# Computing only the chosen experts of a second mixture, by sorting token rows through DRAM

### What is the reference?

```python
scores = jax.nn.softmax(flat @ router_w.T + router_bias, axis=-1)
topk_scores, topk_idx = jax.lax.top_k(scores, TOPK)          # TOPK = 4 of E = 32
topk_scores = topk_scores / jnp.clip(topk_scores.sum(axis=-1, keepdims=True), 1e-12, None)
h = jax.nn.silu(jnp.einsum('nd,ehd->neh', flat, gate_w)) * jnp.einsum('nd,ehd->neh', flat, up_w)
expert_out = jnp.einsum('neh,edh->ned', h, down_w)
sel = jnp.take_along_axis(expert_out, topk_idx[:, :, None], axis=1)
out = (sel * topk_scores[:, :, None]).sum(axis=1)
out = out + jax.nn.silu(flat @ sgate_w.T) * (flat @ sup_w.T) @ sdown_w.T
```

### What does the change do?

The normalised rows of all tokens are kept in SBUF (GpSimd copies them in the second norm phase). The routing of layer 2 becomes `ranking_phase`: it also computes, for every token and each of its 4 choices, a slot in a list sorted by expert, each expert's part padded to whole tiles of 128 rows, separately for two halves of 16 token tiles. While it runs, 2 x 12,288 rows of 512 bytes in DRAM are set to zero. `experts_phase` replaces `moe_phase`. GpSimd writes the rows to their slots with 128 indirect DMAs of 128 rows; meanwhile the shared expert runs in plain f32 over 32 units. Then 192 tiles of sorted rows (96 for each half, padding included) go through in 48 quads of 4: load, transpose, gate and up with the tile's expert's weights, silu, product, transpose, down, store. Weights of all 32 experts are resident and are addressed by registers that TensorE loads. At last 128 indirect DMAs fetch the results back, up to 8 token tiles ahead of the sum that VectorE makes after its quads.

```diff
--- before.py
+++ after.py
+            def _(pool):
+                if distances:
+                    return
+                pool.sem_inc(rows_kept, 1)
...
+class Plan:
+
+
+
+    TOPK, HALVES = 4, 2
+
+    def __init__(self, nc, ctx, d, gate_all):
+        def sb(name, shape, dt=F32):
+            return ctx.enter_context(nc.sbuf_tensor("plan_" + name, shape, dt))
+
+        self.NTH = d.NT // self.HALVES
+        self.TILES = self.NTH * self.TOPK + d.E1
+        assert self.TILES <= P and self.TILES % 16 == 0
+        self.slots = sb("slots", [P, self.TOPK, d.NT], U32)
+        self.weight = sb("weight", [P, d.NT, self.TOPK])
+        self.expert = sb("expert", [1, self.HALVES * self.TILES], I32)
+        rows = self.TILES * P
+        self.x_rows = [nc.dram_tensor(f"expert_x{h}", (rows, P), F32, kind="Internal").ap() for h in range(self.HALVES)]
+        self.y_rows = [nc.dram_tensor(f"expert_y{h}", (rows, P), F32, kind="Internal").ap() for h in range(self.HALVES)]
...
+def ranking_phase(nc, core, d, plan, scores):
...
+            @block.sync
+            def _(sp):
+                sp.wait_ge(zeroed, 1)
+                for h in range(HV):
+                    view = plan.x_rows[h].rearrange("(q p r) c -> q p r c", p=P, r=8)
+                    for q in range(TILES // 8):
+                        sp.dma_start(view[q], zeros[:]).then_inc(cleared, 16)
+                sp.wait_ge(cleared, 16 * HV * (TILES // 8))
...
+                half = NE // 2
+                for c in range(2):
+                    e = slice(c * half, (c + 1) * half)
+                    out = flat(rank_ps[:, e, :])
+                    pe.matmul(out, from_lane[:], flat(member[:, e, :]), start=True, stop=False)
+                    pe.matmul(out, every[:], flat(members[:, e, :]), start=False, stop=True).then_inc(ranked, 1)
...
+                for k in range(K):
+                    also(dve.tensor_tensor(hit[:, k], num, where_f[:, :, k].unsqueeze(1).to_broadcast([P, NE, NT]),
+                                           ALU.is_equal))
+                dve.wait_ge(step, n[0])
+                also(dve.tensor_tensor(some[:], hit[:, 0], hit[:, 1], ALU.add))
+                done(dve.tensor_tensor(member[:], hit[:, 2], hit[:, 3], ALU.add))
+                done(dve.tensor_tensor(member[:], member[:], some[:], ALU.add))
+                dve.tensor_tensor_scan(flat(members[:]), flat(going[:]), flat(member[:]), 0.0, ALU.mult,
+                                       ALU.add).then_inc(members_ready, 1)
...
+                done(dve.tensor_scalar(tiles_i[:], count_ps[:], P / 2 - 0.5, 1.0 / P, ALU.add, ALU.mult))
+                done(dve.tensor_copy(tiles[:], tiles_i[:]))
...
+                done(dve.tensor_tensor(member[:].rearrange("p e (h n) -> p h e n", h=HV),
+                                       rank_ps[:].rearrange("p e (h n) -> p h e n", h=HV),
+                                       first[:].unsqueeze(3).to_broadcast([P, HV, NE, NTH]), ALU.add))
+                for k in range(K):
+                    also(dve.tensor_tensor(hit[:, k], hit[:, k], member[:], ALU.mult))
+                dve.wait_ge(step, n[0])
+                for k in range(K):
+                    also(dve.tensor_reduce(slot_f[:, k, :], hit[:, k].rearrange("p e n -> p n e"), AX.X, ALU.add))
+                dve.wait_ge(step, n[0])
+                done(dve.tensor_copy(plan.slots[:], slot_f[:]))
+                dve.wait_ge(owner_turned, 2)
+                done(dve.tensor_copy(plan.expert[:].rearrange("o (h t) -> o h t", h=HV), owner_ps[:, :, 0:TILES]))
...
+def experts_phase(nc, core, d, plan, gate_all, up_all, down_all):
+
+    NE, K, HV, NTH, TILES = d.E1, plan.TOPK, plan.HALVES, plan.NTH, plan.TILES
+    G, TB = d.B, d.TB
+    N = TB * P
+    SH = gate_all.shape[0] - NE
+    UNITS = G * SH
+    Q, RING = 4, 4
+    QUADS = HV * TILES // Q
...
+    PER_HALF = TILES // Q
+    KEEP = 8
...
+        def quads(eng, step):
+
+
+            for c in range(-1, RING + 2):
+                step(0, c)
+            with eng.Fori(0, QUADS // RING - 2) as k:
+                for c in range(RING + 2, 2 * RING + 2):
+                    step(k, c)
+            for c in range(RING + 2, 2 * RING + 2):
+                step(QUADS // RING - 2, c)
+
+        def exists(k, c):
+            if not isinstance(k, int):
+                return True
+            return 0 <= k * RING + c < QUADS
...
+            @block.sync
...
+                def rows(tensors, j):
+                    h, q = j // PER_HALF, j % PER_HALF
+                    return tensors[h].rearrange("(t p) c -> p t c", p=P)[:, q * Q:(q + 1) * Q, :]
+
+                AHEAD = RING - 1
+                for j in range(-AHEAD, QUADS):
+                    i = j + AHEAD
+                    if i < QUADS:
+                        if i % PER_HALF == 0:
+                            sp.wait_ge(scattered[i // PER_HALF], 16 * NTH * K)
+                        if i >= RING:
+                            sp.wait_ge(x_turned, i - RING + 1)
+                        sp.dma_start(x_in[:, i % RING], rows(plan.x_rows, i)).then_inc(x_loaded[i % RING], 16)
+                    if j >= 0:
+                        sp.wait_ge(y_kept, j + 1)
+                        sp.dma_start(rows(plan.y_rows, j), y_out[:, j % RING]).then_inc(y_stored[j % RING], 16)
+                for b in range(RING):
+                    sp.wait_ge(y_stored[b], 16 * (QUADS // RING))
+
+            @block.gpsimd
+            def _(pool):
+                for h in range(HV):
+                    for n in range(h * NTH, (h + 1) * NTH):
+                        for k in range(K):
+                            pool.indirect_dma_start(
+                                plan.x_rows[h], bass.IndirectOffsetOnAxis(ap=plan.slots[:, k, n:n + 1], axis=0),
+                                core.attn[:, n, :], None).then_inc(scattered[h], 16)
+                for h in range(HV):
+                    for b in range(RING):
+                        pool.wait_ge(y_stored[b], 16 * (PER_HALF // RING) * (h + 1))
+                    for n in range(h * NTH, (h + 1) * NTH):
+                        if n >= KEEP:
+                            pool.wait_ge(combined, (n - KEEP) // TB + 1)
+                        for k in range(K):
+                            pool.indirect_dma_start(
+                                got[:, n % KEEP, k, :], None, plan.y_rows[h],
+                                bass.IndirectOffsetOnAxis(ap=plan.slots[:, k, n:n + 1], axis=0)
+                            ).then_inc(fetched[n % KEEP], 16)
...
+                def shared_wide(u):
+                    g, e = u // SH, u % SH
+                    if u >= 2:
+                        pe.wait_ge(s_h, u - 1)
+                    x = core.xnT[:, g * N:(g + 1) * N]
+                    pe.matmul(wide_ps[:, u % 2, 0:N], shared[0][:, e, :], x, start=True, stop=True).then_inc(s_gate, 1)
+                    pe.matmul(wide_ps[:, u % 2, N:2 * N], shared[1][:, e, :], x, start=True, stop=True).then_inc(s_up, 1)
+
+                def shared_down(u):
+                    g, e = u // SH, u % SH
+                    pe.wait_ge(s_h, u + 1)
+                    if e == 0 and g >= 2:
+                        pe.wait_ge(s_added, g - 1)
+                    for t in range(TB):
+                        op = pe.matmul(y_ps[:, g % 2, t, :], hT[:, u % 2, t, :], shared[2][:, e, :], start=(e == 0 and t == 0),
+                                       stop=(e == SH - 1 and t == TB - 1))
+                    op.then_inc(s_down, 1)
...
+                def owners(k, c):
+                    return nc.values_load_multi_w_load_instructions(
+                        plan.expert[0:1, bass.ds((k * RING + c) * Q, Q)], [pe.engine], min_val=0, max_val=NE - 1)[1]
+
+                def turn_x(k, c):
+                    j = k * RING + c
+                    pe.wait_ge(x_loaded[c % RING], (k + c // RING + 1) * 16)
+                    if exists(k, c - 1):
+                        pe.wait_ge(xT_kept, j)
+                    for q in range(Q):
+                        op = pe.transpose(xT_ps[:, q, :], x_in[:, c % RING, q, :], core.ident[:])
+                    op.then_inc(x_turned, 1)
+
+                def gate_up(k, c):
+                    j = k * RING + c
+                    mine = owners(k, c)
+                    pe.wait_ge(xT_kept, j + 1)
+                    if exists(k, c - 2):
+                        pe.wait_ge(h_done, j - 1)
+                    for q in range(Q):
+                        op = pe.matmul(wide_ps[:, c % 2, q * 2 * P:(q + 1) * 2 * P], xT[:, c % 2, q, :],
+                                       gate_up_w[:, bass.ds(mine[q], 1), :].rearrange("p o c -> p (o c)"),
+                                       start=True, stop=True)
+                    op.then_inc(both_done, 1)
+
+                def turn_h(k, c):
+                    j = k * RING + c
+                    pe.wait_ge(h_done, j + 1)
+                    if exists(k, c - 1):
```

(222 more changed lines are left out.)

103 lines of the change are left out of this document (added).

### Where does the old version spend its time?

One profiled execution on the slowest core, in us unless ns is written; L12 is line 12 of the kernel. 1 busy time (PEld: TensorE's weight loads), 2 busy tenths in 40 slices (PEclk: granted clock), 3 DMA queues, 4 the chain that ended last, 5 costly groups with the idle time before them and its releaser, 6 DMA issues. The chain is left out here.

```text
span 4131.1 us, 64467 instructions
## 1 busy us (share of the span) xinstructions
PE 3502.9 (85%) x16791; PEld 2283.0 (55%) x16791; DVE 3183.7 (77%) x4661; ACT 2261.6 (55%) x4223; POOL 1417.4 (34%) x1145
## 2 busy tenths in 40 slices
PE   4678788887878788887599995499999998999998
PEld 3344445454545454454388884244444446888887
DVE  3698999999999989999355555377777776888887
ACT  1487777778777777778433331144444444433343
POOL 0345454545545454545300000344444441010100
PEclk9999999989999999988799995699999999999999
DMA  0000000000000000000000000000000000000000
GB/s 21 14 24 18 23 19 22 23 18 23 18 23 18 24 18 23 19 22 21 18 11 5 10 5 0 3 1 0 0 0 0 0 0 10 10 11 10 11 10 28
DMA packets 90142, 54.95 MB, mean 13 GB/s; under 512 B 13586, under 2 KB 81806, under 8 KB 89998
## 3 DMA queue, kind: packets, MB, share of 16 engines
q1 hardware_dynamic: 89998, 53.60, 4.3%
HBM read 34.68 MB, written 2.10 MB: 9 GB/s over the span
## 5 line engine op out<-in xcount | busy, mean ns | idle before, releaser
L553 DVE SCALAR_TENSOR_TENSOR x_tokens<-down_ps_m,gate,x_tokens 128x128 f32 (+1 forms) x1408 | 448.9, 349 | 193.9 <-PE down_ps_m L492 192.0
L1390 DVE COPY_PREDICATED cw_table_ps<-cw_masks,cw_table_ps 128x1024 f32<-128x1024 int16 (+5 forms) x384 | 540.8, 1408 | 71.5 <-PE cw_table_ps L1588 21.7
L1581 PE MATMUL cw_scores_ps<-cw_kT,cw_qT 128*128 128x512 f32 x1024 | 548.0, 662 | 25.0 <-ACT cw_kT L1448 17.3
L2094 ACT ACTIVATE la_probsT<-la_turned_ps 128x512 f32<-128x512 f32 x512 | 292.1, 597 | 407.8 <-PE la_turned_ps L2165 407.6
L1600 PE MATMUL cw_turn_ps<-ident,cw_probs 128*128 128x128 f32 x2048 | 325.2, 310 | 223.4 <-ACT cw_probs L1508 113.1
L492 PEld LDWEIGHTS down_ps_m<-w__m,hT_m 128*128 128x128 f32 (+1 forms) x3840 | 478.5, 191 | 40.5 <-DVE hT_m L544 14.1
L492 PE MATMUL down_ps_m<-w__m,hT_m 128*128 128x128 f32 (+1 forms) x3840 | 487.2, 275 | 7.2 <-DVE hT_m L544 4.7
L1600 PEld LDWEIGHTS cw_turn_ps<-ident,cw_probs 128*128 128x128 f32 x2048 | 259.7, 158 | 358.4 <-ACT cw_probsT L1456 177.1
L1462 ACT COPY cw_logits<-cw_scores_ps 128x1024 f32<-128x1024 f32 x256 | 259.8, 1015 | 325.8 <-PE cw_scores_ps L1581 325.8
L474 PE MATMUL gate_ps_m<-x_hi__m,wg_parts__m 128*128 128x512 f32 (+2 forms) x960 | 406.2, 423 | 29.8 <-POOL w_parts__m L446 29.8
L2036 DVE TENSOR_REDUCE la_neg_max<-la_scores_ps 128x1 f32<-128x512 f32 x512 | 329.8, 676 | 109.8 <-PE la_scores_ps L2152 105.8
(11 more groups left out here) (197 smaller groups left out, 7056.1 us busy)
## 6 DMA issues: line engine op xcount, KB each, us to landing
cw_x_batch<-xn_T SPq DMA_DIRECT2D x64, 256.0 KB, 2.4
cw_wout<-Wout_dram SPq DMA_DIRECT2D x256, 32.0 KB
cw_wqk<-Wq_dram SPq DMA_DIRECT2D x64, 64.0 KB, 2.0
cw_wqk<-Wkv_dram SPq DMA_DIRECT2D x64, 64.0 KB, 2.0
cw_wv<-Wkv_dram SPq DMA_DIRECT2D x64, 64.0 KB
wg__m<-gate_all_dram SPq DMA_DIRECT2D x36, 64.0 KB, 1.8
w__m<-up_all_dram SPq DMA_DIRECT2D x36, 64.0 KB, 2.0
w__m<-down_all_dram SPq DMA_DIRECT2D x36, 64.0 KB, 1.9
```

The lines of the kernel that those rows point to most:

```text
L553: op = dve.scalar_tensor_tensor(out=xt, in0=down_ps[:, r, t, :], scalar=we, in1=xt, op0=ALU.mult, op1=ALU.add)
L1390: dve.copy_predicated(rows[:, :, far + 1:H1][:, :, ::-1], masks[:, i, :, far + 1:H1][:, :, ::-1], rows[:, :, 1:H1 - far][:, :, ::-1]).then ...
L1581: op = pe.matmul(scores_ps[:, h, :], qT[:, k, b * P:(b + 1) * P], kT[:, h], start=True, stop=True)
L2094: act.activation(probsT[:, u % 2, c, :], turned_ps[:, c % 2, :], ACT.Exp).then_inc(exp_done, 1)
```

### How fast was the old version?

| | us |
|---|---|
| measured time, median of 3 | 4126.15 (4123.23 to 4126.65) |
| time of the profiled execution | 4132.84 |
| its span | 4131.1 |
| routing of layer 2, VectorE's first operation of it | 2566.94 |
| first weight load of the second mixture issued | 3441.8 |
| first of the four output stores issued | 4121.91 |

### Faster or slower?

New time over old: 1.0281, so slower.

The changed kernel takes 4242.69 us (median of 4, 4238.75 to 4247.34) against 4126.4 us of the kernel before (4 runs): 1.0281 times as long, with a 95% interval from 1.0263 to 1.0299, or 116 us more. The prediction was 4165 us.

A forecast was written before the change was run, and what follows sets the result against it. The prediction took each quad to be bound by a serial chain of copy, store and load, not TensorE. 90 + 505 + 130 = 725 us against 689 us, plus about 20 us, gave 4180 us, shaded to 4165 us, between 4040 and 4320 us.

The forecast's parts named there:

- the sign of the outcome: Whole kernel: slower than before, chance 0.60; faster by over 0.2%, 0.34; within 0.2%, 0.06.
- The mechanism as forecast: Quads: about 4 us of TensorE work, then copy, store issue, transfer and load landing exposed; some 9 us at full clock.
- the size of a quad: Second mixture's quads: 10.5 us each at a clock of 0.7, so 505 us for 48.
- The clock: TensorE in the quads: busy under half of the time, so the clock was taken at 0.7.
- The way to the other side: Second mixture: clock stays full, quad 8.5 us, gather 1 us; 90 + 408 + 111 + 20 replaces 689, kernel 4066 us.
- The tail: After the last quad: 96 serial gathers at 1.2 us, 115 us, plus 15 us for the last sum and store.
- The shared expert and the ranking: Shared expert: 32 units at 2.8 us, 90 us; longer ranking and zeroing 12.6 MB: about 20 us.
- The sum and the shading: Whole kernel: terms gave 4180 us, shaded to 4165 us since the clock may hold in part.

### Why was the prediction right in its direction and wrong in its size?

**The main cause.** In the changed kernel SyncE issues the load of a quad of sorted rows only after the result of the quad four places earlier has been copied out and its store issued, and TensorE needs that load at the start of its very next step. With this load alone issued one place earlier, ahead of that wait, the kernel took 3940.54 us, 0.9595 times the kernel before, while the changed kernel took 1.0281 and, again, 1.029 times. The 48 quads fell from 553.5 to 256.1 us. So the sign of the outcome hangs on this order. The work that the change put in place of the old mixture, padded tiles and plain f32 products included, is far less than what it removed.

**What the 553.5 us are.** 256.1 us are the quads without the wait, at a clock of 0.99. The other 297.4 us are the wait and the low clock together. The profile of the changed kernel counts 204.9 us of wait for the load, in 44 of the 48 quads, 4.7 us each. What is left, 92.5 us, is an estimate of the price of the clock of 0.71; the busy time of TensorE for the same 1,152 products was 303.2 us there and 195.85 us without the wait. At least 56.7 us of this price is shown by a run: with needless products in the idle time, and the load waited for as before, the clock was 0.95 and the quads took 496.8 us. The Trainium skill, on the page "TensorE: Matmul & The Clock Gate", section "HAM oscillation — how this bites in real kernels", tells of a kernel whose wait for each tile's DMA throttles TensorE again for every tile. The trace agrees: the gate products of one quad took 3.78 us behind a wait of 5.01 us, and 1.99 us where needless products filled it.

**The mechanism as forecast: right.** The prediction said that TensorE would hold about 4 us of work a quad at the full clock, and that a copy (0.8 us), a store's issue (0.54), its transfer (about 1) and a load's landing (2.4) would stand open behind it, 4.7 us in all. Measured are 195.85 / 48 = 4.1 us of work at the clock of 0.99, and 4.7 us of wait on the mean. The single terms came out otherwise, and their errors cancel in part. In one quad the copy took 0.68 us, the load was issued 0.41 us after the store, and it landed after 3.1 us, where 2.4 and the transfer's 1 us had been forecast. Another 0.7 us, which the prediction did not name, is the copy's own wait behind two other operations of VectorE.

**The step that failed: the size of a quad.** It was put at 10.5 us, 505 us for 48: the 4 us of work at a clock of 0.7, and the 4.7 us of open wait. It measured 11.5 us. The missing term is the reading of the expert registers, which was given no price. It lies inside the chain from one load to the next: the gate products began 1.89 us after the transposes in the median quad, and 0.90 us after them with constants in place of the registers, which leaves out the choice of the expert. That is about 1.0 us a quad, 47 us in all. With the constants the quads took 472.4 us, 81 us less, at a clock of 0.83 in place of 0.71. So this term, with what it does to the clock, is larger than the 48.5 us by which the quads were forecast too short. The profile puts the gap down to ScalarE's copy, but with constants the gate products began before that copy did.

**The clock: right as a mean, too mild for the work.** It was taken at 0.7 from stretches in which TensorE was busy under half of the time or ran in bursts, and it was 0.71. But the products took 303.2 / 195.85 = 1.55 times as long as at 0.99, and not 1 / 0.7 = 1.43 times: 6.3 us of work a quad where the forecast's terms give 5.7 us, 29 us in all. The mean counts the idle time too, and right behind the wait the gate products ran at the lower level, 3.78 us against 1.99. Against this, four quads had no wait, so the wait came to 4.3 us over all 48 and not 4.7, some 23 us back. The way to the other side, a full clock and quads of 8.5 us, did not come about; even with the clock at 0.95 a quad took 10.35 us, and the kernel stayed 1.0154 times as long as before.

**The tail: 11 us too short.** 96 gathers at 1.2 us and 15 us were forecast; it took 140.8 us. A gather took 0.94 us and 0.30 us of issue, 120 us for the 96, and what stood around them 21 us. With buffers for 16 token tiles in place of 8, 32 gathers fewer stood behind the quads, and the tail was 38.2 us shorter. On the page "DMA: Bandwidth & Descriptors", section "Anatomy of one DMA — SWDGE (gpsimd) path", the Trainium skill puts the fixed cost of such a DMA mostly down to the completion and calls the generation of descriptors small. That is the time of a single DMA. Here the landing took 2.5 us, but 96 gathers in a row were paced by GpSimd at 1.25 us each, not by their landing.

**The shared expert and the ranking.** They were put at 90 and 20 us. The shared expert took 93.3 us with its first loads. VectorE came to the latent attention's first sum 20 us later (2621.49 against 2601.50 us), of which 16.1 us were left at the start of the mixture. The scatters ran beneath the shared expert and the first quads, as forecast.

**The sum and the shading.** The terms gave 56 us more than before, and the forecast was shaded by 15 us toward a clock that might hold, to 39 us. Nothing showed a clock that held. Measured are 116 us. Of the missing 78 us the quads are 48.5, the shading 15, the tail 10.8 and the shared expert 3.3, with 4 us back from the ranking; the other 4 us are the rounding of the sum, and medians against profiled executions.

**What was not tried.** No run takes away both the wait and the register gap, and none changes the landing time of 3.1 us by itself. None lets the copy of the result go ahead of VectorE's other two operations, and none deepens the ring or gives the stores another queue.

### What carries over to other kernels?

In a ring of buffers on one in-order queue, write down for each load what its issue stands behind, and in which step its data is wanted: here a ring of four was refilled only after the result of four places back had left, and from the fifth quad on it exposed the whole landing every time, though four buffers look like enough. Put a price on every register that an engine reads from memory inside its serial chain, and on every serial issue behind the last compute step. When TensorE idles in each iteration, count its remaining work at the lower clock as well.

### What did the runs show of the hardware?

- Needless work made the kernel faster: 4 more f32 products of 512 columns ahead of each wait for a load raised the granted clock from 0.71 to 0.95 and saved 53.7 us.
- Reading four expert numbers into TensorE's registers took one load of 0.33 us and further register operations of up to 0.16 us each. Though it stands ahead of the products in the queue, it was not hidden behind the transposes: the gate products began 1.89 us after them in the median quad, and 0.90 us after them without the reading. TensorE stood idle between the two for 40.6 us in 45 quads, up to 1.2 us at a time.
- An indirect DMA of 128 rows of 512 bytes held GpSimd for 0.94 us, with 0.30 us before the next, and landed in 2.2 us (scatter) or 2.5 us (gather). 119 of them beside the quads in place of 87 left the quads at 554 us.
- Writing 12.6 MB of zeros as 24 DMAs was issued in 28 us and was hidden beneath the ranking on VectorE. Only SyncE waited for it to land, and VectorE's ranking ended 20 us after the last issue, so by the trace the zeroing had no cost of its own; no run leaves it out:

```profile
2567.90 28.38 SPq L2305 DMA_DIRECT2D expert_x<-rk_zeros  x24
...
2616.26 0.34 DVE L2413 CAST plan_expert<-rk_owner_ps 1x192 int32<-1x192 f32 x1
```
